# A routed attention kernel in five-stage slots: low parts of x on VectorE, first products ahead of the mask, and a new order on every engine

## The chip, the cores and the metric

The kernel runs on one core of one Trainium2 chip (trn2). Five engines work side by side and meet through semaphores: TensorE (PE, with weight loads as PEld), VectorE (DVE), ScalarE (ACT), GpSimd (POOL), and SyncE (SP), which here only issues transfers. Each engine takes its instructions strictly in the order in which the program wrote them. The metric is device microseconds of one execution; smaller is better.

## The reference, cut to what matters

```python
# x: 64 sequences of 128 tokens x 512 columns, kind per sequence 0, 1 or 2
attn_in = tanh(einsum('bsd,da->bsa', hidden, W1) + b1)
scores  = einsum('bsa,a->bs', attn_in, v)
mask    = where(kind == 0, l <= j, where(kind == 1, l >= j, l != j))
p       = softmax(where(mask, scores[:, None, :], NEG_INF))
pooled  = einsum('bjl,bld->bjd', p, hidden) / cnt
# in sequence pairs of the kernel: t tokens, 8 experts e
logits  = normalised(pooled) @ normalised(sim) - sigmoid(gates)
m       = logits > 0, or the two best where none is
q, k, v = einsum('tc,ecd,te->td', pooled, {q,k,v}_proj, m)   # sum over active experts
attn    = softmax(causal(q @ k.T / sqrt(D)))
final   = einsum('td,edc,te->tc', attn @ v, o_proj, m * routing_weights)
out     = x + final
```

In the reference the 64 sequences are reshaped for the attention; the kernel attends within 128 tokens each.

## The kernel before, in words

The 64 sequences are worked in 32 pairs. A pair passes five stages, one in each of five consecutive slots, so a slot works on five pairs at once: S (transposes of x, hidden layer, tanh, scores, softmax), F (pooling, router, mask), Q (products of pooled rows with each expert's q, k and v weights), A (attention), O (output products and the addition of x). There are 36 slots; the first and last ones are written out, the others are a loop over two slots. In the code the pairs of a slot are called `S_, F, Q, A_, O`. Numbers are split into two fp16 parts, high and low, and a product is three matmuls (high-high, high-low, low-high).

The order of the work is written by hand: each engine has a function `slot` that lists its steps for the five pairs, and semaphores hold a step until its inputs are there. So a wait of one step holds everything behind it on its engine.

Steps that the change touches:

- `rows_low` (GpSimd, L442 to L448) makes the low part of x's rows: `x_scaled = 16 x`, then `x_lo = x_scaled - x_hi`. Pooling (L1045 to L1052) waits for it through `x_split`, and so does SP's load of a later pair (L357).
- `qkv_expert` (TensorE, L1084 to L1112) is one product, numbered 0 to 15: eight experts for each of the two sequences. The products of an expert that no token of the sequence chose are skipped by a branch on the mask's bits; a matmul of two columns of zeros closes the bank either way. `take_first` (ScalarE) and `take_expert` (VectorE, L732 to L739) scale a product by the mask's share and add it up.
- The mask comes out of a chain of small VectorE instructions, the class `Router` (L818 to L919, with `beats` at L883); `count_tokens` on TensorE (L1072) and `find_bits` on VectorE make the bits.
- `weigh` (GpSimd, L433) multiplies the attention output with the routing weights, which SP spreads over all partitions with a transfer (`wide_weight`, L366). `weighted_high` (ScalarE, L579) and `weighted_low` (VectorE) split the result, and `out_expert` multiplies it with the output weights.
- In the first slots the weights of the experts are loaded through a ring of four buffers and split by `weight_high` (ScalarE, L486) and `weight_low` (VectorE, L711); `router_columns` (L696) prepares the similarity matrix, whose norms come from a power on GpSimd (L418).

## Time and profile before

| what | value |
|---|---|
| median of 3 runs | 1207.18 us (1206.78 to 1208.73) |
| the profiled execution | 1207.36 us |
| its span, first to last instruction | 1205.5 us |
| TensorE busy | 1126.9 us, 93% |
| VectorE busy | 764.7 us, 63% |
| ScalarE busy | 410.5 us, 34% |
| GpSimd busy | 391.0 us, 32% |

Busy time is counted per engine; a wait is the idle time of an engine before an instruction, with what ended it. The ends of matmuls are modelled, so neighbouring matmuls seem to overlap: the time of one in a row is best read from the start of one to the start of the next. The chain that ended last lies on TensorE for 82% of the span.

### The profile page before, as it was taken

To read this page: it belongs to the slowest core of one execution; us is meant where nothing else is said; L and a number is where in the kernel's file an instruction comes from. 1 tells how busy PE (TensorE), PEld (TensorE's weight loads), DVE (VectorE), ACT (ScalarE), POOL (GpSimd) and SP (SyncE) were. 2 spreads that over 40 slices of the span, in tenths; PEclk is the share of its full clock that TensorE was granted. 3 is DMA by queue.
4 is the path that set the end of the run, shared out by engine and by line. 5 is a ranking of instruction groups with operands and counts; after the bars stand their busy time and mean duration, and the time that the engine had idled before them with its cause. 6 is when DMAs were issued, how large, how long until landed. Compare 5 with 4: busy or idle time off the path is not lost.

```text
span 1205.5 us, 23836 instructions
## 1 busy us (share of the span) xinstructions
PE 1126.9 (93%) x8157; PEld 717.0 (59%) x8157; DVE 764.7 (63%) x1807; ACT 410.5 (34%) x975; POOL 391.0 (32%) x356
## 2 busy tenths in 40 slices
PE   3689998999999989899999999999999999989997
PEld 2456665655665656566666666665666666655553
DVE  2867667677556776685775766655654667576542
ACT  3544333343322343343432333322432233332012
POOL 3323332333233323332332333323232323423111
PEclk9799999999999999899999999999999999989998
DMA  6321222112222222022222221122202221211012
GB/s 176 114 89 71 88 80 73 49 67 88 85 87 87 79 79 86 18 93 81 87 87 87 87 79 44 52 87 79 79 17 87 87 73 62 91 70 60 21 71 97
DMA packets 47746, 93.34 MB, mean 77 GB/s; under 512 B 4704, under 2 KB 18016, under 8 KB 43616
## 3 DMA queue, kind: packets, MB, share of 16 engines
q1 hardware_dynamic: 47712, 92.87, 21.9%
q8 instruction: 24, 0.39, 0.1%
q14 instruction: 10, 0.08, 0.0%
HBM read 75.81 MB, written 17.04 MB: 77 GB/s over the span
## 4 chain that ended last, share of the span: by engine, by line
PE 82%; DVE 8%; ACT 3%; issue 3%; POOL 1%; DMA 1%; SPq 1%; DVEq 0%; POOLq 0%
PE ps_out L1169 16%; PE ps_qkv L1109 9%; PE ps_qkv L1110 8%; PE ps_qkv L1111 8%; PE ps_out L1109 6%; PE ps_out L1110 6%; PE ps_out L1111 6%; PE ps_tall L1109 2%; PE ps_tall L1018 2%; PE ps_tall L1110 2%; PE ps_tall L1111 2%; PE ps_front L1028 2%; PE ps_attn L1128 2%; DVE qkv L737 1%; DVE beats L883 1%
## 5 line engine op out<-in xcount | busy, mean ns | idle before, releaser
L438 POOL TENSOR_TENSOR ao_e<-wide_weight,aoT 128x1024 f32<-128x1024 f32 x64 | 151.5, 2386 | 287.0 <-DMA wide_weight<-weight_rows 244.6
L1109 PE MATMUL ps_qkv<-w_hi,pool_hl 128*128 128x384 f16 x676 | 221.6, 328 | 4.6 <-DVE qkv L737 3.7
L1110 PE MATMUL ps_qkv<-w_lo,pool_hl 128*128 128x384 f16 x676 | 221.7, 328 | 0.0
L1111 PE MATMUL ps_qkv<-w_hi,pool_hl 128*128 128x384 f16 x676 | 221.7, 328 | 0.0
L737 DVE SCALAR_TENSOR_TENSOR qkv<-ps_qkv,mask_share,qkv 128x384 f32<-128x384 f32 x224 | 137.2, 612 | 72.0 <-PE ps_qkv L1112 71.7
L737 DVE SCALAR_TENSOR_TENSOR qkv<-ps_out,mask_share,qkv 128x384 f32<-128x384 f32 x160 | 98.2, 614 | 91.6 <-PE ps_out L1112 91.4
L1109 PE MATMUL ps_out<-w_hi,pool_hl 128*128 128x384 f16 x448 | 147.2, 329 | 1.7 <-DVE w_lo L713 1.7
L1111 PE MATMUL ps_out<-w_hi,pool_hl 128*128 128x384 f16 x448 | 147.4, 329 | 0.0
L1110 PE MATMUL ps_out<-w_lo,pool_hl 128*128 128x384 f16 x448 | 147.3, 329 | 0.0
L454 POOL TENSOR_TENSOR sq_half<-pool_sq 128x256 f32<-128x256 f32 x64 | 47.1, 737 | 280.4 <-ACT pool_sq L577 280.4
L526 ACT ACTIVATE qkv<-ps_qkv,mask_share 128x384 f32<-128x384 f32 x64 | 37.2, 581 | 291.3 <-PE ps_qkv L1112 291.2
L1169 PE MATMUL ps_out<-wo_hi,ao_lo 128*128 128x512 f16 x322 | 124.0, 385 | 0.0
L1169 PE MATMUL ps_out<-wo_lo,ao_hi 128*128 128x512 f16 x322 | 123.7, 384 | 0.0
L1169 PE MATMUL ps_out<-wo_hi,ao_hi 128*128 128x512 f16 x309 | 119.0, 385 | 2.3 <-issue 2.0
L444 POOL TENSOR_TENSOR x_scaled<-x_sb,scale_x 128x1024 f32<-128x1024 f32 x32 | 60.6, 1894 | 107.2 <-ACT x_hi L505 107.2
L1109 PEld LDWEIGHTS ps_qkv<-w_hi,pool_hl 128*128 128x128 f16 x676 | 66.4, 98 | 47.3 <-issue 7.4
L1111 PEld LDWEIGHTS ps_qkv<-w_hi,pool_hl 128*128 128x128 f16 x676 | 66.4, 98 | 44.7 <-issue 1.3
L1110 PEld LDWEIGHTS ps_qkv<-w_lo,pool_hl 128*128 128x128 f16 x676 | 66.3, 98 | 34.7 <-issue 1.0
L797 DVE TENSOR_TENSOR ao_lo<-ao_e,ao_hi 128x1024 f16<-128x1024 f32 x64 | 83.0, 1298 | 0.5 <-ACT ao_hi L582 0.5
L582 ACT ACTIVATE ao_hi<-ao_e 128x1024 f16<-128x1024 f32 x64 | 68.0, 1062 | 9.5 <-PE ps_out L1171 9.5
L766 DVE SCALAR_TENSOR_TENSOR pool_hl<-ps_tall,pool_hl 128x512 f16<-128x512 f32 x64 | 43.9, 686 | 42.3 <-ACT pool_sq L577 42.3
L448 POOL TENSOR_TENSOR x_lo<-x_scaled,x_hi 128x1024 f16<-128x1024 f32 x32 | 68.1, 2127 | 2.5
(181 smaller groups left out, 2285.5 us busy)
## 6 DMA issues: line engine op xcount, KB each, us to landing
wide_weight<-weight_rows SPq DMA_DIRECT2D x32, 1024.0 KB, 7.3
x_sb<-in_x_dram SPq DMA_DIRECT2D x32, 512.0 KB, 3.4
xo_sb<-in_x_dram SPq DMA_DIRECT2D x32, 512.0 KB, 4.8
out_dram<-xo_sb SPq DMA_DIRECT2D x64, 256.0 KB, 2.0
w_raw<-in_L_ffn_q_proj_dram SPq DMA_DIRECT2D x8, 256.0 KB, 4.2
w_raw<-in_L_ffn_k_proj_dram SPq DMA_DIRECT2D x8, 256.0 KB, 4.7
w_raw<-in_L_ffn_v_proj_dram SPq DMA_DIRECT2D x8, 256.0 KB, 5.2
wo_raw<-in_L_ffn_o_proj_dram SPq DMA_DIRECT2D x8, 256.0 KB, 4.5
```

The source lines that it names most:

```text
L438: pool.tensor_tensor(out=ao_e[:, t, :, :], in0=wide_weight[:, t, :, :], in1=aoT[:, t:t + 1, :].broadcast_to([P, E, S]), op=ALU.mult)\
L444: pool.tensor_tensor(out=x_scaled[:], in0=x_sb[:, F.slot, :, :], in1=scale_x[:].rearrange("p (a b) -> p a b", a=1).broadcast_to([P, 2, C]) ...
L448: pool.tensor_tensor(out=x_lo[:], in0=x_scaled[:], in1=x_hi[:], op=ALU.subtract).then_inc(x_split, 1)
L454: pool.tensor_tensor(out=sq_half[:, t, :, :], in0=pool_sq[:, t, 0:2, :], in1=pool_sq[:, t, 2:4, :], op=ALU.add).then_inc(sq_halved[t], 1)
L582: act.activation(ao_hi[:, t, :, :], ao_e[:, t, :, :], ACT.Copy).then_inc(ao_hi_ready[t], 1)
L737: dve.scalar_tensor_tensor(out=qkv[:, Q.slot, t, :], in0=product_banks[i], scalar=mask_share[:, Q.slot, t, e:e + 1], in1=qkv[:, Q.slot, t, :],
L766: dve.scalar_tensor_tensor(out=pool_hl[:, F.slot, t, 1, :], in0=ps_tall[t][:].rearrange("p c s -> p (c s)"), scalar=SP_ / SX, in1=pool_hl[ ...
L797: dve.tensor_tensor(out=ao_lo[:, t, :, :], in0=ao_e[:, t, :, :], in1=ao_hi[:, t, :, :], op=ALU.subtract).then_inc(ao_split[t], 1)
L1109: pe.matmul(psum, hi[:, c, :], w_hi[:, e, c, :], start=(c == 0), stop=False)
L1110: pe.matmul(psum, hi[:, c, :], w_lo[:, e, c, :], start=False, stop=False)
L1111: pe.matmul(psum, lo[:, c, :], w_hi[:, e, c, :], start=False, stop=(c == NC - 1))
L1169: pe.matmul(psum, a, b[:, e, :], start=False, stop=False)
```

## The change

- x_lo is made by one VectorE instruction of the form (x times 16) minus x_hi; the two GpSimd instructions and their buffer are gone. It stands between the taking of product 9 and the gates.
- For the first pair, the products of experts 0 to 3 of the first sequence are computed without looking at the mask (`first_products`), in the slot in which the mask is made, and are left out of the next slot. Their results are scaled by the mask's share as before.
- TensorE multiplies zeros (`keep_busy`): eight matmuls in the first slot after the hidden layer and 18 in the second before the router's products.
- The `slot` functions of all engines list their steps in another order. GpSimd weighs before it copies the kinds. SP issues the output weights first, the wide weights directly behind the load of x, the first output before the store of weights, and the second load of x late.

```diff
+    GUESSED = 4
...
+    run(load_out_weights, Q)
+    if S_ is not None:
+        load_x(S_, s_done)
     if A_ is not None:
-        after(sp, y_stored[A_.slot], 32 * A_.turn)
-        sp.dma_start(xo_sb[:, A_.slot, :, :], rows(x, A_)).then_inc(xo_in[A_.slot], 16)
+        widen_weights(A_, a_before)
+    if O is not None:
+        store_out(O, 0, o_done)
+    if Q is not None:
+        store_weights(Q, q_done, q_stored)
     if A_ is not None:
-        after(sp, ao_e_ready[1], A_.before)
-        sp.dma_start(wide_weight[:].rearrange("p t e s -> p (t e s)"),
-                     weight_rows[A_.slot:A_.slot + 1, :, :].rearrange("o r s -> o (r s)").broadcast_to([P, 2 * E * S]))\
-          .then_inc(wide_in, 16)
-    if Q is not None:
-        done, stored = kept(Q.done), kept(16 * Q.done)
-        sp.wait_ge(weightT_copied, done)
-        sp.dma_start(weight_rows[Q.slot, :, :], weightT[:]).then_inc(rows_stored, 16)
-        sp.wait_ge(rows_stored, stored)
+        load_x_again(A_, a_turn)
     if O is not None:
-        for t in range(2):
-            sp.wait_ge(y_ready[t], O.done)
-            sp.dma_start(out[bass.ds(O.n * 2 + t, 1), :, :].rearrange("o s c -> (o s) c"),
-                         xo_sb[:, O.slot, t, :]).then_inc(y_stored[O.slot], 16)
+        store_out(O, 1, o_done)
...
-def rows_low(F):
-    pool.wait_ge(x_hi_ready, F.done)
-    pool.tensor_tensor(out=x_scaled[:], in0=x_sb[:, F.slot, :, :],
-                       in1=scale_x[:].rearrange("p (a b) -> p a b", a=1).broadcast_to([P, 2, C]),
-                       op=ALU.mult).then_inc(x_was_scaled, 1)
-    pool.wait_ge(x_was_scaled, F.done)
-    pool.tensor_tensor(out=x_lo[:], in0=x_scaled[:], in1=x_hi[:], op=ALU.subtract).then_inc(x_split, 1)
...
 def slot(S_, F, Q, A_, O):
+    if O is not None:
+        weigh(O, 0)
+        weigh(O, 1)
     if S_ is not None:
         kinds_of_pair(S_)
         if is_first(S_):
             first_norms()
-    if O is not None:
-        weigh(O, 0)
-        weigh(O, 1)
     if F is not None:
         sum_of_squares(F)
         size_of_pooled(F)
-    if S_ is not None:
-        rows_low(S_)
...
             step(pair, *more)
+    run(take_first, Q, 0)
     out_weights_high(A_, 0)
-    run(take_first, Q, 0)
     run(copy_qk, A_)
     run(copy_p1, F)
     run(weighted_high, O, 0)
@@ -599,22 +615,22 @@
         weight_high(1)
     if is_first(Q):
         weight_high(4)
+    run(pooled_high, F, 0)
     run(exp_attention, A_)
-    run(pooled_high, F, 0)
     run(pooled_high, F, 1)
+    run(copy_p2, A_)
     run(weighted_high, O, 1)
     if is_first(Q):
         weight_high(5)
+    if is_first(Q):
+        weight_high(6)
     if is_first(S_):
         act.wait_ge(b1_in, 16)
-    run(copy_p2, A_)
-    if is_first(Q):
-        weight_high(6)
     run(copy_weights, Q, A_)
+    if S_ is not None and not is_first(S_):
+        blocked_positions(S_)
     if is_first(Q):
         weight_high(7)
-    if S_ is not None and not is_first(S_):
-        blocked_positions(S_)
     run(x_high, S_)
     if is_first(F):
         weight_high(2)
@@ -624,17 +640,17 @@
         act.activation(sig[:], sig[:], ACT.Exp, scale=-1.0).then_inc(gate_exp_ready, 1)
         weight_high(0)
     run(copy_ao, A_)
+    run(take_first, Q, 1)
     out_weights_high(A_, 2)
-    run(take_first, Q, 1)
-    run(tanh, S_)
     run(exp_router, F)
-    out_weights_high(A_, 4)
     if is_first(S_):
         blocked_positions(S_)
+    run(tanh, S_)
     run(exp_front, S_)
+    out_weights_high(A_, 4)
+    out_weights_high(A_, 6)
     if is_first(F):
         weight_high(3)
-    out_weights_high(A_, 6)
...
+def rows_low(F):
+    dve.wait_ge(x_hi_ready, F.done)
+    dve.scalar_tensor_tensor(out=x_lo[:], in0=x_sb[:, F.slot, :, :], scalar=SX, in1=x_hi[:], op0=ALU.mult,
+                             op1=ALU.subtract).then_inc(x_split, 1)
...
     run(p1_low, F)
     run(max_attention, A_)
+    route(Router.inverse_sums)
     run(take_expert, Q, 0, 1)
-    route(Router.inverse_sums)
-    if is_first(F):
-        shares_of_all()
-        sums_of_columns()
-        weight_low(0)
-    route(Router.shares)
     if is_first(Q):
         weight_low(4)
+    run(take_expert, Q, 0, 2)
+    if is_first(F):
+        shares_of_all()
     run(pooled_low, F, 0)
-    run(take_expert, Q, 0, 2)
+    route(Router.shares)
     run(pooled_low, F, 1)
+    if is_first(F):
+        weight_low(1)
+    out_weights_low(A_, 0)
     run(take_expert, Q, 0, 3)
-    out_weights_low(A_, 0)
-    if is_first(F):
-        router_columns()
-        weight_low(1)
+    run(weighted_low, O, 0)
     if is_first(Q):
         weight_low(5)
-    run(weighted_low, O, 0)
+    if is_first(F):
+        router_columns()
+    run(factors, A_)
     if is_first(Q):
         weight_low(6)
-    run(factors, A_)
     run(take_expert, Q, 0, 4)
     route(Router.take_products, Router.join_parts)
     run(take_expert, Q, 0, 5)
-    route(Router.norms, Router.guard_norms, Router.inverse_norms)
+    route(Router.norms, Router.guard_norms, Router.inverse_norms, Router.logit_scales)
     run(take_expert, Q, 0, 6)
+    route(Router.scale_logits)
     if is_first(Q):
         weight_low(7)
-    route(Router.logit_scales, Router.scale_logits)
+    route(Router.logits)
     run(x_low, S_)
-    route(Router.logits)
+    route(Router.differences)
     if is_first(S_):
         kinds_of_all()
         squares_of_columns()
     run(take_expert, Q, 0, 7)
-    route(Router.differences, Router.comparisons)
+    route(Router.comparisons)
     run(weighted_low, O, 1)
     run(take_expert, Q, 1, 1)
+    run(rows_low, S_)
+    out_weights_low(A_, 2)
     route(Router.gates)
-    out_weights_low(A_, 2)
-    route(Router.two_best)
     run(add_x, O, 0)
-    route(Router.set_mask, Router.keep_mask, Router.sum_weights)
+    route(Router.two_best, Router.set_mask, Router.keep_mask)
     run(take_expert, Q, 1, 2)
+    route(Router.sum_weights)
+    if is_first(S_):
+        weight_low(0)
     run(find_bits, F)
     run(max_front, S_)
+    if is_first(S_):
+        sums_of_columns()
+    run(take_expert, Q, 1, 3)
+    out_weights_low(A_, 4)
+    run(take_expert, Q, 1, 4)
     if is_first(F):
         weight_low(2)
-    run(take_expert, Q, 1, 3)
-    run(take_expert, Q, 1, 4)
-    out_weights_low(A_, 4)
     run(take_expert, Q, 1, 5)
     run(take_expert, Q, 1, 6)
+    out_weights_low(A_, 6)
     run(take_expert, Q, 1, 7)
-    out_weights_low(A_, 6)
+    if is_first(F):
+        weight_low(3)
...
+def keep_busy(count):
+    pe.wait_ge(consts_ready, 1)
+    for _ in range(count):
+        pe.matmul(narrow[1], zeros16[:, 0:P], zeros16[:], start=True, stop=True)
...
+def first_products(e):
+
+    pe.wait_ge(w_split, e + 1)
+    hi, lo = (pool_hl[:, 0, 0, k, :].rearrange("p (c s) -> p c s", c=NC) for k in range(2))
+    for c in range(NC):
+        pe.matmul(product_banks[e], hi[:, c, :], w_hi[:, e, c, :], start=(c == 0), stop=False)
+        pe.matmul(product_banks[e], hi[:, c, :], w_lo[:, e, c, :], start=False, stop=False)
+        last = pe.matmul(product_banks[e], lo[:, c, :], w_hi[:, e, c, :], start=False, stop=(c == NC - 1))
+    last.then_inc(expert_ready[e], 1)
...
     def q(*numbers):
         for i in numbers if Q is not None else ():
+            if is_first(Q) and i < GUESSED:
+                continue
             qkv_expert(S_, F, Q, O, i, q_bits)
...
         q_bits = load_bits(Q)
+    run(transpose_p1, F)
     q(0)
-    run(transpose_p1, F)
     run(transpose_qk, A_)
     q(1)
     run(attention_scores, A_)
@@ -1199,27 +1242,42 @@
     q(5)
     run(transpose_weights, Q, A_)
     run(attention_output, A_)
+    if is_first(F):
+        keep_busy(18)
     run(router_products, F)
     q(6)
     run(transpose_x, S_)
+    if is_first(F):
+        first_products(0)
     q(7)
     o(0, 1, 2, 3)
     q(8)
-    o(4, 5, 6, 7)
+    o(4)
     q(9)
+    o(5, 6, 7)
     run(hidden, S_)
+    if is_first(S_):
+        keep_busy(8)
     q(10, 11)
+    o(8, 9)
     run(scores, S_)
+    run(count_tokens, F)
+    if is_first(F):
+        first_products(1)
+    if is_first(F):
+        first_products(2)
+    o(10)
+    if is_first(F):
+        first_products(3)
     if is_first(S_):
         squares_of_columns()
-    o(8)
-    run(count_tokens, F)
-    o(9)
     q(12)
-    o(10)
+    o(11)
     q(13)
-    o(11, 12, 13)
-    q(14, 15)
+    o(12)
+    q(14)
+    o(13)
+    q(15)
     o(14, 15)
 slots(slot, pe)
```

On VectorE, in a steady slot, from the low part of the transposed x to the gates (`logit` to `two`). Before:

```order
L728 SCALAR_TENSOR_TENSOR xT_lo<-ps_tall,xT_hi 128x4x128 x2
L869 TENSOR_TENSOR logit<-lg_scaled,sig 128x16
L737 SCALAR_TENSOR_TENSOR qkv<-ps_out,mask_share,qkv 128x384
L875 TENSOR_TENSOR diff<-logit 128x128
L879 TENSOR_REDUCE best<-logit 128x2
L883 TENSOR_TENSOR beats<-diff,tie 128x128
L887 TENSOR_SCALAR best_pos<-best 128x2
L797 TENSOR_TENSOR ao_lo<-ao_e,ao_hi 128x1024
L737 SCALAR_TENSOR_TENSOR qkv<-ps_qkv,mask_share,qkv 128x384
L891 SCALAR_TENSOR_TENSOR gated<-logit,best_pos 128x16
L893 TENSOR_SCALAR two<-best 128x2
```

With the change:

```order
L890 TENSOR_TENSOR logit<-lg_scaled,sig 128x16
L749 SCALAR_TENSOR_TENSOR xT_lo<-ps_tall,xT_hi 128x4x128 x2
L896 TENSOR_TENSOR diff<-logit 128x128
L900 TENSOR_REDUCE best<-logit 128x2
L758 SCALAR_TENSOR_TENSOR qkv<-ps_out,mask_share,qkv 128x384
L904 TENSOR_TENSOR beats<-diff,tie 128x128
L908 TENSOR_SCALAR best_pos<-best 128x2
L818 TENSOR_TENSOR ao_lo<-ao_e,ao_hi 128x1024
L758 SCALAR_TENSOR_TENSOR qkv<-ps_qkv,mask_share,qkv 128x384
L710 SCALAR_TENSOR_TENSOR x_lo<-x_sb,x_hi 128x1024
L912 SCALAR_TENSOR_TENSOR gated<-logit,best_pos 128x16
L914 TENSOR_SCALAR two<-best 128x2
```

The two instructions of logits now stand ahead of the transposed x's low part, `beats` behind a taken product, and x_lo is new behind the product that is taken before the gates.

On ScalarE, in a steady slot, from the first `ao_hi` to the copy of the routing weights (`p,sum` are the attention's exponentials, `ao_hi` the high part of the weighed attention, `p2T` the copy of the transposed attention weights). Before:

```order
L582 ACTIVATE ao_hi<-ao_e 128x1024
L537 ACTIVATE p,sum<-s,m 128x128 x2
L574 ACTIVATE pool_hl<-ps_tall 128x512
L577 ACTIVATE pool_sq<-ps_tall 128x512
L574 ACTIVATE pool_hl<-ps_tall 128x512
L577 ACTIVATE pool_sq<-ps_tall 128x512
L582 ACTIVATE ao_hi<-ao_e 128x1024
L551 ACTIVATE p2T<-ps_attn 128x256
L564 ACTIVATE weightT<-ps_attn 16x128
```

With the change:

```order
L598 ACTIVATE ao_hi<-ao_e 128x1024
L590 ACTIVATE pool_hl<-ps_tall 128x512
L593 ACTIVATE pool_sq<-ps_tall 128x512
L553 ACTIVATE p,sum<-s,m 128x128 x2
L590 ACTIVATE pool_hl<-ps_tall 128x512
L593 ACTIVATE pool_sq<-ps_tall 128x512
L567 ACTIVATE p2T<-ps_attn 128x256
L598 ACTIVATE ao_hi<-ao_e 128x1024
L580 ACTIVATE weightT<-ps_attn 16x128
```

One pooled part moved ahead of the exponentials, and `p2T` ahead of the second `ao_hi`.

On TensorE, from the end of the first slot's hidden layer to the first pooling. Before:

```order
L1028 MATMUL ps_front<-xT_hi,W_hi 128x256
L1028 MATMUL ps_front<-xT_lo,W_hi 128x256
L1028 MATMUL ps_front<-xT_hi,W_lo 128x256
L1035 MATMUL ps_front<-h_sb,v_wide 128x256
L1008 MATMUL ps_attn<-sim_sq,ones 128x8 x4
L1011 MATMUL ps_qkv<-zeros 128x384 x2
L1011 MATMUL ps_out<-zeros 128x384 x2
L1040 MATMUL ps_front<-ident,p 128x128 x2
L1050 MATMUL ps_tall<-p1T_hi,x_hi 128x128
```

With the change:

```order
L1059 MATMUL ps_front<-xT_lo,W_hi 128x256
L1059 MATMUL ps_front<-xT_hi,W_lo 128x256
L1042 MATMUL ps_qkv<-zeros 128x384 x8
L1066 MATMUL ps_front<-h_sb,v_wide 128x256
L1034 MATMUL ps_attn<-sim_sq,ones 128x8 x4
L1037 MATMUL ps_qkv<-zeros 128x384 x2
L1037 MATMUL ps_out<-zeros 128x384 x2
L1071 MATMUL ps_front<-ident,p 128x128 x2
L1081 MATMUL ps_tall<-p1T_hi,x_hi 128x128
```

Eight matmuls of zeros now stand between the hidden layer and the scores.

## Rows read from the trace of the kernel before

**Rows 1.** The page, busy time of the engines (share of the span) and instructions.
```profile
PE 1126.9 (93%) x8157; PEld 717.0 (59%) x8157; DVE 764.7 (63%) x1807; ACT 410.5 (34%) x975; POOL 391.0 (32%) x356
```

**Rows 2.** Windows by stage: stretch, length, busy us of each engine, granted clock, DMA.
```profile
0.00:47.00 47.00, 19.20 (x104) 14.17 (x104) 23.76 (x75) 17.91 (x36) 18.50 (x48) 0.86 0.47 130
...
113.00:1081.00 968.00, 936.00 (x6917) 599.95 (x6915) 629.82 (x1504) 339.43 (x829) 329.33 (x277) 0.99 0.21 75
```

**Rows 3.** TensorE's waits from 113 to 1081 us: total us, times, longest.
```profile
PE ps_attn L1142 <- ACT p2T L551: 8.8, 7, 2.7
PE ps_qkv L1112 <- DVE qkv L737: 6.9, 5, 3.1
PE ps_front L1074 <- DVE mask L907: 3.9, 6, 2.2
```

**Rows 4.** Windows of the five steady stretches at granted clock 0.50.
```profile
273.20:276.50 3.30, 3.27 (x11) 1.39 (x12) 2.88 (x9) 0.88 (x4) 0.00 (x0) 0.50 1.03 339
...
sum 23.30, PE 22.04 PEld 11.42 DVE 13.92 ACT 4.59 POOL 1.87; mean PE 4.41 PEld 2.28 DVE 2.78 ACT 0.92 POOL 0.37
```

**Rows 5.** Timeline, 16 to 28 us: start, length, instruction, idle before it and releaser.
```profile
16.72 0.64 PE L1040 MATMUL ps_front<-ident,p 128*128 128x128 f32 x2
...
25.43 2.12 POOL L448 TENSOR_TENSOR x_lo<-x_scaled,x_hi 128x1024 f16<-128x1024 f32 x1
...
27.61 0.29 PE L1050 MATMUL ps_tall<-p1T_hi,x_hi 128*128 128x128 f16 x1 [10.26 <-POOL x_lo L448]
```

**Rows 6.** ScalarE's lines: count, busy us, mean ns, idle before.
```profile
L515 ACT ACTIVATE dist_sq<-dist,kind 128x128 f32<-128x128 f32 x64 | 21.7, 385 | 0.0
```

**Rows 7.** Timeline of VectorE and TensorE, 31 to 47 us.
```profile
31.51 0.69 DVE L766 SCALAR_TENSOR_TENSOR pool_hl<-ps_tall,pool_hl 128x512 f16<-128x512 f32 x1 [0.59 <-ACT pool_sq L577]
...
34.52 0.34 PE L1062 MATMUL ps_front<-ones,sq_sum 128*128 128x1 f32 x1 [4.16 <-DVE sig L709]
...
46.75 0.19 PE L1112 MATMUL ps_qkv<-zeros 128*128 128x2 f16 x1 [3.00 <-issue]
```

**Rows 8.** VectorE's lines by form: count, busy us, mean ns, idle before.
```profile
L883 DVE TENSOR_TENSOR beats<-diff,tie 128x128 f32<-128x128 f32 x32 | 57.9, 1810 | 1.1
...
L875 DVE TENSOR_TENSOR diff<-logit 128x128 f32<-128x128 f32 x32 | 37.6, 1176 | 0.0
...
L713 DVE SCALAR_TENSOR_TENSOR w_lo<-w_raw,w_hi 128x1536 f16<-128x1536 f32 x8 | 13.9, 1751 | 0.7 <-ACT w_hi L488 0.7
...
L721 DVE SCALAR_TENSOR_TENSOR wo_lo<-wo_raw,wo_hi 128x1024 f16<-128x1024 f32 x4 | 5.9, 1485 | 0.0
```

**Rows 9.** Timeline of TensorE: first matmul and closing zeros of product 1, first pair.
```profile
47.72 0.53 PE L1109 MATMUL ps_qkv<-w_hi,pool_hl 128*128 128x384 f16 x1
...
51.42 0.17 PE L1112 MATMUL ps_qkv<-zeros 128*128 128x2 f16 x1
```

**Rows 10.** Timeline of VectorE and GpSimd, second slot, 39 to 45 us.
```profile
39.68 0.29 DVE L883 TENSOR_TENSOR beats<-diff,tie 128x128 f32<-128x128 f32 x1
...
40.85 1.84 DVE L903 TENSOR_TENSOR chosen<-chosen,positive 128x16 f32<-128x16 f32 x1
...
42.74 2.14 POOL L448 TENSOR_TENSOR x_lo<-x_scaled,x_hi 128x1024 f16<-128x1024 f32 x1
...
42.80 2.10 DVE L908 TENSOR_TENSOR mask_share<-chosen,share 128x16 f32<-128x16 f32 x1
```

**Rows 11.** Timeline of ScalarE in the third and fourth slots: the output weights.
```profile
81.62 1.06 ACT L494 ACTIVATE wo_hi<-wo_raw 128x1024 f16<-128x1024 f32 x1 [5.24 <-DMA wo_raw<-in_L_ffn_o_proj_dram]
```

**Rows 12.** Timeline of ScalarE and TensorE in a slot with few experts, 497 to 499 us.
```profile
497.27 1.07 ACT L582 ACTIVATE ao_hi<-ao_e 128x1024 f16<-128x1024 f32 x1
...
498.75 0.45 PE L1142 MATMUL ps_attn<-ident,weight 128*128 128x128 f32 x1 [2.71 <-ACT p2T L551]
```

**Rows 13.** Timeline of GpSimd and ScalarE about a slot's end, 278 to 283 us.
```profile
278.41 4.67 POOL L438 TENSOR_TENSOR ao_e<-wide_weight,aoT 128x1024 f32<-128x1024 f32 x2 [8.66 <-DMA wide_weight<-weight_rows]
...
282.55 1.06 ACT L582 ACTIVATE ao_hi<-ao_e 128x1024 f16<-128x1024 f32 x1
```

More of the change, by code:

```diff
@@ L351, in kept, with load_x, load_out_weights @@
                 return value if isinstance(value, int) else sp.snap(value)
[L353 to L356 removed]
+            def load_x(S_, done):
+                ahead = S_.back(-2)
+                if not (isinstance(ahead.n, int) and ahead.n >= PAIRS):
+                    sp.wait_ge(x_split, done)
                     sp.dma_start(x_sb[:, ahead.slot, :, :], rows(x, ahead)).then_inc(x_in[ahead.slot], 16)
+            def load_out_weights(Q):
                 if is_first(Q):
```

48 lines of the change are left out of this document (33 added, 15 removed).

## The prediction

> **What bounds the kernel now.** I read the page's engine rows first, then the windows by stage, then TensorE's own waits, and last the timeline where a wait is long. TensorE is busy for 93% of the span [rows 1], so a microsecond counts only if it shortens TensorE's queue. The windows by stage show where TensorE has room: in the first 47 us it works 19.2 us, in the steady part from 113 to 1081 us 936 of 968 us [rows 2]. So the start loses about 28 us and the steady part about 31 us to waiting. The waits of the steady part have three large entries: 8.8 us in seven waits for ScalarE's copy of the transposed attention weights (L1142 for L551), 6.9 us in five waits for VectorE's taking of products (L1112 for L737), 3.9 us in six waits for the mask (L1074 for L907) [rows 3]. Beside that the granted clock stood at 0.50, the 1.2 GHz level, in five stretches of the steady part that add up to 23.3 us, each after sparse work on TensorE [rows 4]; at the other level they would have taken half, so 11.7 us are lost in them.
>
> **The start.** The first pooling waits 10.3 us for x_lo [rows 5]. There x_lo comes late on GpSimd, behind other work, and ends at 27.55 (25.43 and 2.12). The transposes of p1 were done near 17.4. In the changed kernel x_lo is one VectorE instruction in the first slot, well before that. What is late next is the chain through tanh: four position instructions of 385 ns [rows 6] now stand ahead of tanh on ScalarE and shift scores, p1 and its transposes by up to 1.5 us, and eight matmuls of zeros stand in that wait. From the transposes at 16.72 [rows 5], 1.3 us later, plus 1.5 us for the copy and its low part, pooling starts near 19.5 instead of 27.61: 8.1 us sooner.
>
> The router products then wait for the columns of the similarity matrix. Before, the second low part of the pooled rows began at 31.51 and ended 4.6 us after pooling began; the products began at 34.52 [rows 7]. The order on VectorE now puts the split of expert 1's weights (1.75 us [rows 8]) ahead of the columns (2.3 us, from 32.2 to 34.5). So 19.5 + 4.6 + 1.8 + 2.3 = 28.2 instead of 34.5: 6.3 us sooner. The 18 zeros cover that wait: a product of twelve 384-column matmuls took 3.70 us at 1.2 GHz (47.72 to 51.42) [rows 9], so 18 take 5.6 us, from pooling's end near 22.1 to 27.7. They cost nothing as long as the columns end later; all uncovered, 26 zeros would cost 8.0 us, and if they hold the clock at 2.4 GHz they give back up to half of the 3.7 us of that first product. I take 0.
>
> From there to the mask VectorE was held up by GpSimd: two small products of 128x16 took 1.84 and 2.10 us, each until x_scaled and x_lo on GpSimd ended, where even the larger beats (128x128) took 0.29 us with GpSimd idle [rows 10]. Without these two GpSimd instructions at least 3.94 - 2 x 0.29 = 3.4 us go, and x_lo's 1.3 us (below) come in: the bits of the mask are 6.3 + 3.4 - 1.3 = 8.4 us sooner than before, where TensorE could start its first product at 46.75, after a wait of 3.0 us [rows 7]. The four first products now run where TensorE waits, but the third and fourth need weight splits that VectorE makes after the front softmax, so they end about 7 us after the bits; that leaves pooling of the second slot about 6 us sooner. In that slot three products (one of the four, number 0, was masked off for the first pair) are not done again, some 7 us at the mixed clock, yet the remaining products wait for the splits of experts 4 to 7 on VectorE, 1.75 us each behind ScalarE's part. I take 7 of the 8.4 us as kept. In the third slot ScalarE waited 5.24 us for the output weights [rows 11], because their loads were queued behind the wait for a later x_lo; they now come first on SP's queue. TensorE felt about 1 us of it. Start: 7 + 1 = 8 us; bounds 3 (the splits bind) and 14 (nothing binds).
>
> **The steady slots.** Moving x_lo off GpSimd acts on VectorE everywhere: beats took 1810 ns on average against 290, diff, of the same shape, 1176 ns, so 1.5 + 0.9 = 2.4 us a slot go [rows 8, 10]. The added split has the form of the output weights' split, 128x1024, 1485 ns on average over four of which one was held up [rows 8]; nothing in this trace shows x_lo itself on VectorE. I take 1.3 us; the ends are 1.17 (the weights' split by 1024/1536) and 1.49 (the four with the held one). So VectorE is relieved by 1.1 us net a slot, and the product before x_lo by the whole 2.4.
>
> Here the row and a rule agree on a mechanism that could turn against the change. In the start the held products ended with GpSimd's instruction [rows 10]. The Trainium skill ("SBUF — State Buffer", Who interferes with whom) says that a VectorE instruction with two SBUF inputs and a GpSimd instruction that reads SBUF shut each other out for their whole length, whichever starts first. By it x_lo is such an instruction too, and would wait wherever GpSimd weighs attention rows; the trace agrees for the held products, and for x_lo it is part of the slower rival below.
>
> Terms: of the 6.9 us for taken products, the waits were 3.1 at most, so 2.4 us less covers nearly all: 6 us. The mask comes 1.1 us sooner, and two output products now stand ahead of its count: 3 of 3.9 us. The copy of the attention weights stood behind a split of ao_hi of 1.07 us on ScalarE (497.27, then TensorE's wait of 2.71 us ended at 498.75) [rows 12]; the split now comes after. Exponentials come after one pooled part instead of before both, so about 0.9 us of each of the seven waits goes: 6 us. Fewer waits mean fewer stretches at 1.2 GHz; I take 5 of the 11.7 us, ends 0 and 11.7. New waits of the new order: x_lo now delays the gates, tanh stands behind the router's exponential, and p1's transposes stand ahead of product 0, so that they wait where a slot is short. None of these waits is in the trace; with seven short slots (those of the copy's waits) and up to 1 us each I take 3 us, ends 0 and 15 (half a microsecond a slot). Steady: 6 + 3 + 6 + 5 - 3 = 17 us.
>
> Sum: the profiled execution took 1207.4 us, 1.9 us more than its span and 0.2 us above the median of 1207.18. 1207.4 - 8 - 17 = 1182. The last slots gain at most 1 us by the copy's new place; I leave it out.
>
> **Rivals.**
> 1. Only the start gains: the waits of the steady slots close at one place and open at the next, because a slot with few experts is bound by its own chain and not by one wait. For it: the waits are only 3% of the steady part and have many names [rows 3]. Against it: two of the three large ones have one instruction as cause. 1207.4 - 8 - 2 = 1197.
> 2. More than forecast: nearly all of the 31 us of waits and of the 11.7 us of slow clock go, since a slot without a wait also keeps its clock. For it: the stretches of rows 4 each follow waits. 1207.4 - 8 - 33 = 1166.
> 3. Slower: x_lo is late. SP waits for x_lo before it loads the wide weights; GpSimd weighs when they land, and ScalarE's ao_hi, which stands ahead of the pooled parts, waits for that. Before, weighing began at 278.41 and its first half ended near 280.8; ao_hi began at 282.55 [rows 13]: a margin of 1.8 us. On VectorE x_lo stands behind beats, a split and a taken product, at most 3.6 us, less the 2.4 us of relief: at most 1.2 us later, so the margin holds. If the relief fails (something else holds beats, or x_lo is itself shut out), x_lo is 3.6 us late, 1.8 us over the margin; in half of the 28 steady slots (36 slots, less four of the start and four of the end) that is 25 us: 1207.4 - 8 + 25 = 1224. It decides from a lateness of 2.4 us on (1.8, plus the start's 8 us spread over 14 slots).
> 4. No change: gains of the start lost to new waits, near 1207.
>
> **Chances.** Forecast 0.55, rival 1 0.2, rival 2 0.14, rival 3 0.07, rival 4 0.04. The range 1162 to 1202 takes in the forecast, rivals 1 and 2 and the new waits' bound of 15 us short of its last part. Faster by over 0.2%, which is about what a measurement of this kernel can tell from no change: 0.55 + 0.2 + 0.14 = 0.89; within it 0.04; slower 0.07.
>
> **What would show it.** First pooling near 19.5 and no wait for GpSimd before it; router products near 28; the second slot's pooling near 45; beats and diff near 0.29 us throughout and x_lo near 1.3; no waits of L1112's kind above 0.5 us; the copy's waits down to half; fewer than five slow stretches; ao_hi never waiting for GpSimd. Wrong if beats keeps its 1.8 us, if ao_hi waits for weighing, if TensorE's busy share of the steady part stays at 936 of 968, or if the zeros still run when the columns are ready.

## The result, and the profile after

The changed kernel takes 1169.01 us in the median (four runs, 1168.09 to 1170.5), the kernel before 1206.98 beside it: a ratio of 0.968 [0.967, 0.970]. The forecast was 1182, so the sign is right and the gain is 38 us instead of 25; the time lies nearer to the second rival (1166) than to the forecast. One kernel's time varies by a few microseconds from execution to execution, with the places where the granted clock falls; so kernels are compared by medians, and every table by stage is of one profiled execution.

The page's row of engines, after, answers to [rows 1]:

```profile
PE 1116.6 (96%) x8191; PEld 714.7 (61%) x8191; DVE 711.3 (61%) x1839; ACT 411.6 (35%) x975; POOL 263.8 (23%) x291
```

To see where 39 us of the profiled execution went (1207.36 to 1168.23), both spans are cut at the same two places in the program: the first transposes of x in the fifth slot and in the last slot that has them. Windows of the kernel before (stretch, length, busy us of each engine, granted clock, DMA), then of the kernel after:

```profile
0.00:126.06 126.06, 91.13 (x670) 62.16 (x670) 82.54 (x202) 55.35 (x113) 42.31 (x71) 0.93 0.35 108
126.06:1081.35 955.29, 923.85 (x6802) 591.07 (x6801) 621.10 (x1485) 331.44 (x810) 322.91 (x270) 0.99 0.21 76
1081.35:1205.50 124.15, 111.89 (x690) 63.79 (x688) 61.07 (x121) 23.70 (x52) 25.80 (x15) 0.96 0.17 60
```

```profile
0.00:116.07 116.07, 92.62 (x703) 62.23 (x704) 78.58 (x207) 55.52 (x113) 28.40 (x62) 0.97 0.38 117
116.07:1045.70 929.63, 912.46 (x6803) 588.73 (x6801) 574.46 (x1512) 332.37 (x810) 213.38 (x216) 1.00 0.22 77
1045.70:1166.40 120.70, 111.56 (x690) 63.76 (x688) 58.27 (x120) 23.73 (x52) 22.02 (x13) 0.96 0.19 66
```

The start is 10.0 us shorter, the steady part 25.7, the end 3.4. In the steady part TensorE's idle time falls from 31.4 to 17.2 us (length less busy), and its busy time by 11.4 us with the same number of matmuls. Part of that is the clock. The five stretches of [rows 4] have become two:

```profile
415.40:418.80 3.40, 3.40 (x17) 1.62 (x14) 2.91 (x11) 0.03 (x1) 0.71 (x1) 0.50 0.00 0
1029.80:1033.20 3.40, 3.40 (x13) 1.55 (x11) 0.95 (x2) 0.00 (x0) 0.00 (x0) 0.50 0.17 67
sum 6.80, PE 6.80 PEld 3.16 DVE 3.86 ACT 0.03 POOL 0.71; mean PE 3.40 PEld 1.58 DVE 1.93 ACT 0.01 POOL 0.35
```

That is 23.3 - 6.8 = 16.5 us less at 1.2 GHz, worth half, 8.3 us; the other 3.1 us of busy time have no row that names them. TensorE's waits between 113 and 1046 us (total us, times, longest) answer to [rows 3]:

```profile
PE ps_attn L1176 <- ACT p L553: 4.0, 4, 1.1
PE ps_attn L1183 <- ACT p2T L567: 2.5, 4, 0.8
PE ps_attn L1169 <- ACT qkT L523: 2.1, 3, 0.7
```

The waits for taken products and for the mask are no longer among the large ones, the copy's (now L1183) are down from 8.8 to 2.5 us, and a new kind leads: for the attention's exponentials (L1176), which now stand behind a pooled part.

The start, TensorE's timeline (start, length, instruction, idle before it and releaser):

```profile
18.52 0.27 PE L1081 MATMUL ps_tall<-p1T_hi,x_hi 128*128 128x128 f16 x1 [1.02 <-DVE p1T_lo L781]
...
21.04 3.99 PE L1042 MATMUL ps_qkv<-zeros 128*128 128x384 f16 x18
...
27.25 0.35 PE L1093 MATMUL ps_front<-ones,sq_sum 128*128 128x1 f32 x2 [2.23 <-DVE sig L730]
...
37.88 0.34 PE L1151 MATMUL ps_out<-w_hi,pool_hl 128*128 128x384 f16 x1 [0.98 <-DVE w_lo L734]
...
42.26 0.38 PE L1071 MATMUL ps_front<-ident,p 128*128 128x128 f32 x2
43.66 0.22 PE L1081 MATMUL ps_tall<-p1T_hi,x_hi 128*128 128x128 f16 x1 [1.02 <-DVE p1T_lo L781]
```

Pooling starts at 18.52 without a wait for GpSimd (27.61 in [rows 5]); the 18 zeros end at 25.03, before the columns are ready; the router products start at 27.25 (34.52 in [rows 7]).

VectorE's lines after (count, busy us, mean ns, idle before), for [rows 8]:

```profile
L710 DVE SCALAR_TENSOR_TENSOR x_lo<-x_sb,x_hi 128x1024 f16<-128x1024 f32 x32 | 42.0, 1311 | 0.0
...
L904 DVE TENSOR_TENSOR beats<-diff,tie 128x128 f32<-128x128 f32 x32 | 12.3, 385 | 0.0
L896 DVE TENSOR_TENSOR diff<-logit 128x128 f32<-128x128 f32 x32 | 9.0, 282 | 0.0
```

### The profile page after: what moved, and what is told of

Same layout as the page of the kernel before. It is cut to its first block, busy times and chain, and to the rows that moved or that the text cites. A ratio compares the mean times of both kernels' runs of the same rounds, so it can differ in the third digit from the quotient of the medians.

```text
span 1166.4 us, 23849 instructions
## 1 busy us (share of the span) xinstructions
PE 1116.6 (96%) x8191; PEld 714.7 (61%) x8191; DVE 711.3 (61%) x1839; ACT 411.6 (35%) x975; POOL 263.8 (23%) x291
## 4 chain that ended last, share of the span: by engine, by line
PE 89%; DVE 4%; ACT 3%; issue 2%; POOL 1%; DMA 0%; SPq 0%; DVEq 0%; POOLq 0%
PE ps_out L1210 18%; PE ps_qkv L1140 9%; PE ps_qkv L1142 9%; PE ps_qkv L1141 9%; PE ps_out L1140 6%; PE ps_out L1141 6%; PE ps_out L1142 6%; PE ps_front L1059 3%; PE ps_tall L1140 2%; PE ps_tall L1049 2%; PE ps_tall L1142 2%; PE ps_tall L1141 2%; PE ps_attn L1169 2%; PE ps_attn L1162 1%; PE ps_out L1206 1%
## 5 line engine op out<-in xcount | busy, mean ns | idle before, releaser
L1140 PE MATMUL ps_qkv<-w_hi,pool_hl 128*128 128x384 f16 x672 | 219.3, 326 | 3.8 <-DVE w_lo L734 3.2
L1142 PE MATMUL ps_qkv<-w_hi,pool_hl 128*128 128x384 f16 x672 | 219.6, 327 | 0.0
L1140 PE MATMUL ps_out<-w_hi,pool_hl 128*128 128x384 f16 x440 | 143.9, 327 | 1.8 <-DVE w_lo L734 1.8
L1141 PE MATMUL ps_out<-w_lo,pool_hl 128*128 128x384 f16 x440 | 144.0, 327 | 0.0
L1142 PE MATMUL ps_out<-w_hi,pool_hl 128*128 128x384 f16 x440 | 143.9, 327 | 0.0
L818 DVE TENSOR_TENSOR ao_lo<-ao_e,ao_hi 128x1024 f16<-128x1024 f32 x64 | 78.7, 1230 | 1.7 <-ACT ao_hi L598 1.7
L826 DVE SCALAR_TENSOR_TENSOR xo_sb<-ps_out,factor,xo_sb 128x512 f32<-128x512 f32 x64 | 47.8, 747 | 32.8 <-PE ps_out L1212 25.5
L561 ACT ACTIVATE p<-s,m 128x128 f32<-128x128 f32 x64 | 25.2, 394 | 110.9 <-DVE m L777 110.9
L758 DVE SCALAR_TENSOR_TENSOR qkv<-ps_tall,mask_share,qkv 128x384 f32<-128x384 f32 x64 | 39.6, 618 | 38.4 <-PE ps_tall L1143 37.5
```

The lines of the kernel that those rows point to most:

```text
L758: dve.scalar_tensor_tensor(out=qkv[:, Q.slot, t, :], in0=product_banks[i], scalar=mask_share[:, Q.slot, t, e:e + 1], in1=qkv[:, Q.slot, t, :],
L818: dve.tensor_tensor(out=ao_lo[:, t, :, :], in0=ao_e[:, t, :, :], in1=ao_hi[:, t, :, :], op=ALU.subtract).then_inc(ao_split[t], 1)
L826: dve.scalar_tensor_tensor(out=xo_sb[:, O.slot, t, :], in0=ps_out[t][:], scalar=factor[:, O.slot, t:t + 1], in1=xo_sb[:, O.slot, t, :], op ...
L1140: pe.matmul(psum, hi[:, c, :], w_hi[:, e, c, :], start=(c == 0), stop=False)
L1141: pe.matmul(psum, hi[:, c, :], w_lo[:, e, c, :], start=False, stop=False)
L1142: pe.matmul(psum, lo[:, c, :], w_hi[:, e, c, :], start=False, stop=(c == NC - 1))
```

## The experiments

The question was why the gain was larger than the sum: did each wait go by its own cause, did the relief of VectorE do it, or the new order? The table holds, for the profiled execution of each kernel, the three parts cut as above, and beside them the median of its runs.

| kernel | start | steady | end | median |
|---|---|---|---|---|
| before | 126.1 | 955.3 | 124.1 | 1206.98 |
| x_lo alone | 118.7 | 954.5 | 122.5 | 1198.24 |
| changed, x_lo on GpSimd | 122.2 | 938.8 | 119.4 | 1182.42 |
| changed | 116.1 | 929.6 | 120.7 | 1169.01 |
| no zeros | 118.6 | 928.0 | 120.7 | 1171.37 |
| no first products | 117.0 | 932.1 | 120.5 | 1164.45 |
| exponentials ahead | 116.8 | 943.7 | 119.2 | 1183.34 |
| exponentials and copy as before | 115.7 | 949.9 | 119.6 | 1185.36 |
| TensorE's order as before | 118.1 | 949.5 | 122.7 | 1190.10 |
| two first products | 117.5 | 928.1 | 120.8 | 1166.26 |
| two, and split 3 later | 114.5 | 930.7 | 120.6 | 1165.04 |
| x_lo later | 114.2 | 944.4 | 119.3 | 1182.86 |
| SyncE's order as before | 121.4 | 928.1 | 116.2 | 1169.25 |
| two, split 3 later, zeros at the end | 113.0 | 930.6 | 116.7 | 1162.11 |

The profiled execution is not always near the median. That of the kernel without first products is the slowest of six (1171.36 us; the other five took 1164.01 to 1166.0), so its row of stages does not explain its median.

**x_lo alone, and everything but x_lo.** The first puts x_lo on VectorE in the kernel before; the second undoes just that in the changed kernel.

```diff
-                if S_ is not None:
-                    rows_low(S_)
...
                 run(take_expert, Q, 1, 1)
+                run(rows_low, S_)
```

> The kernel before with one part of the change alone: x_lo is made by one VectorE instruction, at the same place between the taking of product 9 and the gates, and GpSimd's two instructions are gone; every order, the first products and the zeros are as before. Theory A (the relief of VectorE is the main cause of the gain): pooling starts some 7 us sooner, the waits for taken products (6.9 us) and for the mask (3.9 us) go down by two thirds in the steady slots, the copy's 8.8 us stay: about 1207 - 6 - 10 = 1191 us. Theory B (the new order is the main cause): only the start gains, 5 us, and the steady slots 2 us: about 1200 us. Theory C (x_lo is late behind SP's old order and delays the wide weights): 1207 or more.

> The changed kernel with this part undone: x_lo is again made by GpSimd's two instructions at the end of its slot; the new order, the first products and the zeros stay. Theory A (relief of VectorE): beats is back at 1.8 us on average, pooling in the start waits for GpSimd again, and most of the gain goes: 1169 + 20 = 1189 us or more. Theory B (order): the start loses some 5 us, the steady slots little: 1169 + 7 = 1176 us. If the two parts were independent, this kernel and the one with x_lo alone would share out the 38 us between them; if more than 38 us are missing in sum, each part needs the other.

x_lo alone takes 1198.24 us, 0.993 [0.990, 0.996] of before: nearly all in the start, and nothing in the steady part. Its steady waits:

```profile
PE ps_attn L1138 <- ACT p2T L541: 8.8, 7, 2.7
PE ps_front L1070 <- DVE mask L902: 8.6, 11, 1.5
PE ps_front L1031 <- ACT h_sb L521: 4.7, 9, 0.5
```

The waits for taken products are gone, as its price said, and those for the mask grew from 3.9 to 8.6 us: the same time at the next place. So theory A fell for this kernel, and B named its result. In the other arm, 1182.42 us, 0.981 [0.978, 0.984], the order without x_lo brings 955.3 - 938.8 = 16.5 us in the steady part. It lies between the theories, 13 us above the changed kernel where A expected 20 or more and B 7, and beats took 1.15 us on average, not 1.8. Its first wait is the old one:

```profile
PE ps_qkv L1151 <- DVE qkv L767: 6.1, 5, 2.9
```

Alone the two parts save 9 and 25 us by the medians, together 38. In the steady part it is plainer: 0.8 and 16.5 alone, 25.7 together. The 9 us that x_lo brings there exist only behind the new order.

**The zeros and the first products.**

```diff
-                if is_first(F):
-                    keep_busy(18)
...
-                if is_first(S_):
-                    keep_busy(8)
```

> The changed kernel without the matmuls of zeros (neither the eight nor the 18). Theory A (the zeros keep the clock up and cost nothing): the granted clock stays at 0.50 from the start until the second slot's products, the scores take 1.2 instead of 0.7 us and the first product that does not look at the mask 3.7 us instead of about 2; the chain to the mask is not TensorE's, so 1 to 3 us slower: 1171 us. Theory B (no effect, since VectorE's splits of weights bind the start): 1169 us within 0.5. Theory C (the zeros stand in the way): 1 us faster.

```diff
-    GUESSED = 4
+    GUESSED = 0
...
-                if is_first(F):
-                    first_products(0)
...
```

> The changed kernel without the four products that do not look at the mask: the first sequence's products 0 to 3 run in the next slot by their bits, as all others. Theory A (the work ahead of the mask is saved whole): three products come back to a slot in which TensorE is bound, about 2.3 to 3.7 us each less the waits for weight splits of that slot (1.35, 1.85 and 1.81 us), so 4 to 6 us slower: 1174 us. Theory B (the splits of weights bind the next slot anyway, and the third and fourth first product delay it as much as they save): within 1 us of 1169.

Without zeros 1171.37 us, some 2 us more, but the ratios to before, 0.972 [0.969, 0.975] and 0.968 [0.967, 0.970], overlap; A's size is right and not shown by the medians. Its mechanism shows in the profiled execution. Without zeros the 384-column matmuls of the first product start 0.32 us apart until 33.8 us and about 0.16 us apart behind; in the changed kernel they start 0.16 us apart from the first one (29.00, 29.16). The spacing is read here because the clock column gives 1.00 for the first 47 us of that execution. Pooling of the second pair comes at 46.08, in the changed kernel at 43.66. TensorE without zeros:

```profile
31.26 0.53 PE L1151 MATMUL ps_qkv<-w_hi,pool_hl 128*128 128x384 f16 x1
31.58 0.53 PE L1152 MATMUL ps_qkv<-w_lo,pool_hl 128*128 128x384 f16 x1
...
34.11 0.33 PE L1151 MATMUL ps_qkv<-w_hi,pool_hl 128*128 128x384 f16 x1
34.28 0.33 PE L1152 MATMUL ps_qkv<-w_lo,pool_hl 128*128 128x384 f16 x1
...
46.08 0.22 PE L1081 MATMUL ps_tall<-p1T_hi,x_hi 128*128 128x128 f16 x1 [1.02 <-DVE p1T_lo L781]
```

Without first products 1164.45, 0.966 [0.963, 0.969]: 4.6 us less, where A expected 5 more; these intervals overlap too, so the next kernel tests it by dose.

> The changed kernel with two instead of four products that do not look at the mask (experts 0 and 1). Without any of them the kernel was 4 us faster, not slower. Theory A (the third and fourth wait for weight splits, 0.98 and 0.29 us, and hold back the transposes of p1, which were ready at 37.1 and ran at 42.3, and with them pooling and the chain to the mask): with two, p1 is transposed near 37.5, and product 1 still runs where TensorE waits: 1169 - 5 = 1164 us. Theory B (the first products as such cost the time, since product 0 is masked off and TensorE's clock or VectorE's order in the second slot suffers): half of the four us, 1167 us. Theory C (the four us are steady slots at another clock by chance): 1169 us.

With two of the four 1166.26 us, 0.964 [0.962, 0.967]. TensorE's timeline in that kernel:

```profile
37.13 0.44 PE L1071 MATMUL ps_front<-ident,p 128*128 128x128 f32 x2 [0.23 <-ACT p L561]
40.73 0.27 PE L1081 MATMUL ps_tall<-p1T_hi,x_hi 128*128 128x128 f16 x1 [3.15 <-DVE p1T_lo L781]
```

p1 of the second pair is transposed at 37.13 instead of 42.26, and pooling of that pair (called pooling of the second slot in the prediction and the expectations) starts 2.9 us sooner than at 43.66. So the third and fourth first product held back this chain. Of the 5.1 us, 2.2 are lost again, since p1's copy now stands behind the split of expert 3's weights on ScalarE and VectorE. In this execution even the 2.9 us were not kept: behind the wait the granted clock stood at 0.50 for 6.8 us from 39.8 on, and the start took 117.5 us against 116.1. The next kernel moves that split behind p1's parts:

```diff
                 if is_first(Q):
+                    weight_high(3)
                     weight_high(4)
...
-                if is_first(F):
-                    weight_high(3)
...
                 route(Router.inverse_sums)
+                if is_first(Q):
+                    weight_low(3)
...
-                if is_first(F):
-                    weight_low(3)
```

> The changed kernel with two first products and with the split of expert 3's weights behind p1's parts instead of ahead of them, on ScalarE and on VectorE. With two first products alone p1 was transposed at 37.1, but its copy waited for that split (38.83) and its low part for expert 2's on VectorE (40.16), pooling waited 3.15 us, and the granted clock fell to 0.50 for 6.8 us. Theory A (this wait is what the start still loses): pooling of the second slot at 39 instead of 41.2, no slow stretch behind it, so 2 + 3 us less than the profiled 1168.3: 1163 us, and the runs lie closer together than 1162.9 to 1168.3. Theory B (VectorE's splits of experts 4 to 7 bind the second slot): 1166 us, no gain.

It starts pooling at 39.76 after a wait of 1.02 us, although its clock fell earlier in the start, and takes 1165.04 us, 0.963 [0.961, 0.966]: faster than the changed kernel, whose interval lies above. The median stands between both theories, and the runs do not lie closer together (1161.34 to 1167.71), as A had expected.

**ScalarE's order.** Exponentials ahead of both pooled parts, first with the copy at its new place, then with the old one:

```diff
+                run(exp_attention, A_)
                 run(pooled_high, F, 0)
-                run(exp_attention, A_)
                 run(pooled_high, F, 1)
```

> The changed kernel with one step of ScalarE moved: the attention's exponentials stand ahead of both pooled parts again, the copy of the transposed attention weights keeps its new place ahead of the second split. In the profile of the changed kernel TensorE waits 5.9 us in five waits for these exponentials. Theory A (the waits are the price of their place): they go, and the pooled parts, about 1.2 us later, find TensorE busy: 1169 - 4 = 1165 us. Theory B (the pooled parts stand ahead of the chain to the mask, which then comes later): the mask's waits take their place, 1169 to 1173 us.

> The changed kernel with exponentials and copy of the attention weights both at their old places on ScalarE (exponentials ahead of the pooled parts, copy behind the second split of the weighted rows). Theory A (the prediction's term of 6 us): the waits for the copy are back near 8.8 us, those for the exponentials go, and some slots fall to 1.2 GHz again: 1169 + 5 = 1174 us. Theory B (the copy's waits close at one place and open at the next, so the place is worth nothing): 1169 within 1.

1183.34 us, 0.980 [0.978, 0.983], and 1185.36 us, 0.981 [0.979, 0.983]: the exponentials' place is worth 14 us. The copy's is worth 2 beside it by the medians, and the two intervals overlap, so these 2 are not shown. Nor was the copy's old place tried with the exponentials at their new one. The steady waits of the first kernel, then of the second:

```profile
PE ps_front L1093 <- POOL sq_sum L473: 10.1, 12, 1.6
PE ps_attn L1183 <- ACT p2T L567: 3.5, 4, 1.8
```

```profile
PE ps_attn L1183 <- ACT p2T L567: 8.2, 6, 2.7
PE ps_front L1093 <- POOL sq_sum L473: 5.4, 12, 0.6
```

The copy's waits rise by 4.7 us from the first to the second, and those for the squares fall by as much. The theories of these two kernels expected at most 1174, and none named this wait: the router products wait for GpSimd's sum of squares. One slot of the first kernel shows the order (GpSimd, VectorE, TensorE):

```profile
313.97 1.50 POOL L473 TENSOR_TENSOR sq_sum<-sq_half 128x128 f32<-128x128 f32 x1
...
313.94 1.21 DVE L818 TENSOR_TENSOR ao_lo<-ao_e,ao_hi 128x1024 f16<-128x1024 f32 x1
...
315.52 0.38 PE L1093 MATMUL ps_front<-ones,sq_sum 128*128 128x1 f32 x2 [0.33 <-POOL sq_sum L473]
```

And the same instructions of the same slot in the changed kernel:

```profile
309.83 0.46 POOL L473 TENSOR_TENSOR sq_sum<-sq_half 128x128 f32<-128x128 f32 x1
...
310.12 1.25 DVE L818 TENSOR_TENSOR ao_lo<-ao_e,ao_hi 128x1024 f16<-128x1024 f32 x1
```

With the squares later by the exponentials, GpSimd's sum begins 0.03 us behind VectorE's ao_lo, lasts 1.50 instead of 0.46 us and ends 0.32 us behind ao_lo's end; in this profile the sum takes over 1 us 26 times, 24 of them beside ao_lo, in that of the changed kernel twice, both in the start. In the changed kernel the sum begins first. The Trainium skill ("SBUF — State Buffer", Who interferes with whom) says that a VectorE instruction with two SBUF inputs and a GpSimd instruction that reads SBUF exclude each other for a whole instruction, and that the order of issue, not the shape, decides who is held; the trace agrees, with 1.50 against 0.46 us for one instruction in the two orders.

How much of the 14 us is this collision is in part argued. If a held sum ends 1.04 us later than a free one, the hold covers 7.4 of the 10.1 us (an estimate, from the 12 waits one by one); the rest is that the squares come later. Beside the waits, the profiled execution of the first kernel has 17.0 us of the steady part at granted clock 0.50 instead of 6.8. No run keeps the exponentials ahead and moves ao_lo aside.

**TensorE's order.**

```diff
+                q(0)
                 run(transpose_p1, F)
-                q(0)
...
-                o(8, 9)
                 run(scores, S_)
...
+                o(8)
                 run(count_tokens, F)
...
```

> The changed kernel with TensorE's old order of steps (product 0 ahead of the transposes of p1, the hidden layer behind product 9 only, no output product ahead of the scores and the count of tokens); the first products and the zeros stay. With x_lo alone on VectorE the waits for taken products went, but those for the mask rose from 1.7 to 7.8 us and those for tanh from 2.4 to 4.7 between 113 and 1040 us. Theory A (two output products ahead of the count cover the mask, and that is what lets the relief of VectorE through): mask and tanh waits are back at about 12 us, 1169 + 8 = 1177 us. Theory B (VectorE's and ScalarE's orders alone do it): 1169 to 1171 us.

1190.10 us, 0.985 [0.983, 0.987], 21 us more. A names the mechanism, with less than half of the price, and puts it mainly on the mask; the wait that shows is the one for tanh. In the new order two output products lie between the hidden layer and the scores, and tanh, which now stands behind the router's exponential, is covered by them:

```profile
PE ps_front L1066 <- ACT h_sb L547: 12.9, 11, 1.3
```

**The slower rival by dose, and SyncE.**

```diff
-                run(rows_low, S_)
                 out_weights_low(A_, 2)
...
                 run(max_front, S_)
+                run(rows_low, S_)
```

> The changed kernel with x_lo later on VectorE: behind the mask, the bits and the maximum of the front softmax, some 3 us later than between product 9 and the gates; the mask comes 1.2 us sooner. Theory A (the prediction's slower rival: x_lo delays SP's load of x, the wide weights behind it, weighing and ScalarE's split, and decides from a margin of 1.8 us on): the split of ao waits for GpSimd in part of the slots, 1 us or more in half of 28: 1169 + 14 = 1183 us or more. Theory B (the gates ahead of x_lo are worth more, since the margin holds): 1169 - 2 = 1167 us. Theory C (neither): within 1 us of 1169.

> The changed kernel with SyncE's old order: the output weights behind the load of x, the second load of x ahead of the wide weights, the store of weights ahead of both outputs. Theory A (SyncE's order matters only in the third slot): ScalarE waits for the output weights again, TensorE feels 1 us: 1170 us. Theory B (the wide weights come later behind the second load of x, which waits for an output's store, and the split of ao is late in the steady slots): 1169 + 8 = 1177 us or more.

x_lo late takes 1182.86 us, 0.979 [0.976, 0.982]: A, with its mechanism. ScalarE's split waits for weighing, and TensorE for the exponentials behind that split (4.0 us in the changed kernel); total us, times, longest:

```profile
ACT ao_hi L598 <- POOL ao_e L462: 41.9, 16, 4.5
PE ps_attn L1176 <- ACT p L553: 12.8, 8, 4.0
```

The dose was larger than written: x_lo ends 15.1 us after the slot's first transposes (mean of the 28 steady slots), in the changed kernel 8.8, in the kernel before 6.9. So the change itself made x_lo 1.9 us later, and ao_hi had room for that: in the changed kernel it waits for GpSimd once, 1.5 us. Part of that room is SyncE's new order: with the old one ao_hi waits for GpSimd five times, 9.9 us in all, though the steady part is no longer (928.1 us).

SyncE's old order gives 1169.25 us, 0.969 [0.966, 0.972], like the changed kernel and near theory A; but its start is 5.3 us longer, 4.4 of that in the third and fourth slots, whose output weights come later, and in that execution the end kept its clock. So two differences hide each other in that median: three of its six executions took 1166.8 to 1167.6 us at a mean clock of 0.994, the others 1170.9 to 1175.9 at 0.985 to 0.990. That led to the last kernel: two first products, split 3 later, and zeros in the waits of the last two slots.

```diff
...
+                if A_ is None and O is not None:
+                    keep_busy(11)
                 run(transpose_p1, F)
...
                 run(attention_scores, A_)
+                if Q is None and A_ is not None:
+                    keep_busy(10)
...
```

> The changed kernel with two first products, expert 3's split behind p1's parts, and matmuls of zeros where TensorE waits in the last two slots (3, 10 and 2 of them in the waits of 0.69, 1.88 and 0.47 us of the last attention, 11 in the wait of 2.07 us of the last slot). In all kernels whose last part was read but one, the granted clock falls to 0.50 behind these waits, for 6.8 + 3.4 us and about 2 at the very end; in the one where it did not, the last part took 116.2 instead of 120.7 us. Theory A (the slow clock is the price of the waits, and zeros in them buy it back): the last part takes 116 us, in all 1165 - 5 = 1160 us. Theory B (the clock falls all the same, or the zeros delay the products behind them): 1165 to 1167 us.

It takes 1162.11 us (1161.42 to 1162.92), 0.963 [0.962, 0.965]: faster than the kernel before and the changed one. In the changed kernel the clock stood at 0.50 behind a wait of 1.88 us (windows, then timeline):

```profile
1139.00:1145.80 6.80, 6.20 (x17) 2.91 (x18) 1.75 (x4) 1.79 (x4) 3.73 (x2) 0.50 0.26 110
```

```profile
1139.13 0.69 PE L1176 MATMUL ps_attn<-ident,p 128*128 128x128 f32 x2 [1.88 <-ACT p L553]
```

Here the zeros stand in that wait, and the last part is at full clock (windows, then timeline):

```profile
1043.60:1160.30 116.70, 111.61 (x717) 64.45 (x714) 58.35 (x121) 23.64 (x52) 22.28 (x13) 1.00 0.20 69
```

```profile
1135.33 1.79 PE L1041 MATMUL ps_qkv<-zeros 128*128 128x384 f16 x10
```

4 us less in the last part than in the changed kernel, as theory A had it. All five executions have a mean clock of 0.993 or 0.994; those of the kernel without these zeros have 0.987 to 0.994, and the medians of the two, 3 us apart, have intervals that overlap.

## Why the prediction was right, and where it was not

The sign held, and so did the two causes: x_lo's two GpSimd instructions and a few badly placed steps were what TensorE waited for. Which step was worth what came out otherwise in several terms. The sum was 14 us short: 2 in the start, 8.7 in the steady part, 3.4 in the end.

- **Start, 8 us forecast, 10.0 measured, by other parts than written.** Pooling at 18.52 (19.5 forecast), router products at 27.25 (28.2), pooling of the second pair at 43.66 (45): each about 1 us sooner. But the three saved products, which the step set against the splits and counted into its 7 us, show no gain: by the medians the kernel with four first products is slower than with two or none. And the output weights' place on SyncE's queue, 1 us in the sum, is worth 4.4 us by the kernel with the old order.
- **x_lo on VectorE, 1.3 us forecast.** 1.31 us on average, near the forecast partly by luck: 30 of the 32 take 1.22 us, and two that run while GpSimd weighs take 3.06 and 2.43. diff and beats are at 0.28 and 0.39 us; two of the 32 beats are held beside weighing too (2.01 and 1.87 us), which I had left out.
- **Taken products and mask, 6 + 3 us.** Both kinds of wait went nearly whole, 10.8 us. The reason given, VectorE's relief, is half of it: relief alone moved the wait to the mask and gained 0.8 us, and the order alone left 6.1 us of waits for taken products.
- **The copy, 6 us.** Its waits fell by 6.3, which looks exact; that the copy's place saved this time is not shown. Both old places together cost 16 us, of which the copy's own is 2 by the medians; the rest is the exponentials' place, which the step priced only as time ahead of the copy. That it lets the squares reach GpSimd before ao_lo starts was not seen.
- **New waits, -3 us.** The named ones (x_lo ahead of the gates, tanh behind the router's exponential, p1's transposes ahead of product 0) hardly appear; 4.0 us appear at the exponentials instead. The term's size is right by luck, its place is not.
- **Clock, 5 us.** This is the most mis-sized term of the steady part: the slow stretches gave back 8.3 us, all of the busy time 11.4, against a bound of 11.7 for which I took less than half. The waits were nearer: 6 + 3 + 6 - 3 = 12 us forecast, 14.3 us less idle time measured. It is not one odd pair of executions: 13 executions of the kernel before have a mean clock of 0.971 to 0.990 (the profiled one 0.979), the four of the changed kernel 0.987 to 0.990.
- **End, left out at 0 to 1 us; 3.4 measured.** TensorE's order as before loses 2.0 of it again.

Of the rivals, the first (only the start gains) is what x_lo alone does. The second, 1166 us, was the nearest in time: the steady part lost 25.7 of the 33 us that it named, though 17.2 of the 31.4 us of idle time are still there. The third was the one that decides from a lateness: it is real, but the margin of 1.8 us was read from one of the four narrowest of 28 slots; over these slots of the kernel before, ao_hi begins 6.2 us behind the end of its half's weighing on average. What stays open: 3.1 us of busy time without a row, the copy's place alone, the share of the collision in the exponentials' 14 us, and how much of the differences below 3 us between kernels is the clock of single executions.

## What to carry to other kernels

A slot in which several engines meet several times has more than one wait that is nearly late, so removing one may give nothing and undoing one may cost several times its own total; price an order by the chains that it moves, not by the waits of one profile. When a step is moved, look at what it then runs beside on the engines that share an input path. Work done ahead of its condition is a gain only while its own inputs are early: here two products ahead of the mask were at least as good as four, and none were no worse than two.

## What the runs showed of the hardware

- The clock falls behind short waits, and not each time. The end of the kernel with SyncE's old order has the waits of the changed kernel (0.69, 1.88, 0.47 and 2.07 us) and yet its last part ran at 1.00 throughout and took 116.2 us instead of 120.7. In the kernel with exponentials ahead, with the same four waits, it stood at 0.50 for 3.4 + 3.4 us there instead of 6.8 + 3.4, and the last part took 119.2. With matmuls of zeros in these waits the runs lie within 1.5 us of each other (1161.42 to 1162.92), without them within 6.4 (1161.34 to 1167.71).
- A held instruction needs only 0.03 us to lose: sq_sum behind ao_lo, 1.50 us instead of 0.46. x_lo itself was held twice, both times behind a weighing that had begun on GpSimd: 3.06 and 2.43 us against a median of 1.22 (shortest, median and longest in ns):

```profile
L710 DVE SCALAR_TENSOR_TENSOR x_lo<-x_sb,x_hi x32: 1214/1216/3060, 10.1 to 1053.5; 128x1024 f16<-128x1024 f32 x32
```
